# Attention's end: square with bias out of PSUM, the norm's bound behind the root, the last division on VectorE, the second norm turned in halves, late mats behind tile two

**Profile.** One profiled execution on the slowest core, in us unless ns is written; L12 is line 12 of the kernel. 1 busy time (PEld: TensorE's weight loads), 2 busy tenths in 40 slices (PEclk: granted clock), 3 DMA queues, 4 the chain that ended last, 5 costly groups with the idle time before them and its releaser, 6 DMA issues.

```text
span 174.4 us, 3136 instructions; the slowest of 8 cores (172.7 to 174.4 us)
## 1 busy us (share of the span) xinstructions
PE 144.2 (83%) x837; PEld 111.4 (64%) x837; DVE 113.0 (65%) x214; ACT 91.1 (52%) x251; POOL 87.1 (50%) x95
## 2 busy tenths in 40 slices
PE   0199877995997499799999999995998797999850
PEld 0198776983885188557776887351678645888730
DVE  0008645869999989974999971459886452454452
ACT  1115546769997459965774600128667633144701
POOL 7914039932488799999799990222447000000000
PEclk9999999999699969999999999999699999999998
DMA  4799999999300200000000000399999900000001
GB/s 108 220 308 332 291 310 320 285 351 219 89 0 0 60 6 2 0 4 0 0 0 0 4 2 0 112 309 319 277 338 249 359 2 4 0 0 0 0 0 60
DMA packets 6752, 21.53 MB, mean 123 GB/s; under 512 B 3248, under 2 KB 3504, under 8 KB 5840
## 3 DMA queue, kind: packets, MB, share of 16 engines
q1 hardware_dynamic: 5152, 10.23, 20.5%
q0 software_dynamic: 864, 11.01, 20.0%
q10 hardware_dynamic: 720, 0.09, 0.4%
HBM read 21.07 MB, written 0.26 MB: 122 GB/s over the span
## 4 chain that ended last, share of the span: by engine, by line
PE 67%; DVE 13%; issue 6%; ACT 6%; DMA 4%; POOL 2%; DVEq 0%; SPq 0%; ACTq 0%; POOLq 0%
PE bank L1059 9%; PE bank L1276 8%; PE bank L1034 7%; PE bank L973 4%; PE bank L1068 4%; PE bank L1126 4%; PE bank L1230 4%; DMA win<-in_w_in 4%; DVE state L744 3%; PE bank L1014 3%; PE bank L1297 3%; PE bank L993 3%; PE bank L1216 3%; PE bank L1208 3%; PE bank L1258 2%
## 5 line engine op out<-in xcount | busy, mean ns | idle before, releaser
L368 POOL TENSOR_TENSOR prod<-state,c_all 128x512 f32<-128x512 f32 x31 | 40.4, 1318 | 11.3 <-DVE state L744 11.3
L497 ACT ACTIVATE decay<-dt,neg_a 128x126 f32<-128x126 f32 x128 | 39.0, 388 | 7.5 <-DVE state L744 6.9
L744 DVE TENSOR_TENSOR_SCAN state<-decay,bank 128x512 f32<-128x512 f32 x32 | 37.9, 1207 | 2.6 <-PE bank L1034 2.3
L1059 PEld LDWEIGHTS bank<-prod,ident 128*128 128x128 f32 x168 | 21.5, 200 | 1.8 <-issue 1.5
L1059 PE MATMUL bank<-prod,ident 128*128 128x128 f32 x168 | 22.5, 283 | 0.0
L1034 PE MATMUL bank<-diag_hi,du_t 128*128 128x512 f32 x32 | 16.9, 528 | 4.4 <-DVE state L744 3.0
L973 PE MATMUL bank<-xt,win 128*128 128x128 f32 x64 | 10.0, 326 | 7.9 <-DMA win<-in_w_in 7.9
L665 DVE SCALAR_TENSOR_TENSOR xs<-bank,cw,xs 128x126 f32<-128x126 f32 (+2 forms) x24 | 6.9, 341 | 14.0 <-ACT xs L440 13.4
L375 POOL TENSOR_TENSOR prod<-prod 128x512 f32<-128x512 f32 x11 | 14.3, 1296 | 1.6
L973 PEld LDWEIGHTS bank<-xt,win 128*128 128x128 f32 x64 | 9.6, 239 | 7.9 <-issue 7.9
L1034 PE MATMUL bank<-diag_lo,du_t 128*128 128x512 f32 x32 | 13.1, 409 | 0.0
(11 more groups left out here) (167 smaller groups left out, 294.9 us busy)
## 6 DMA issues: line engine op xcount, KB each, us to landing
win<-in_w_in SPq DMA_DIRECT2D x8, 512.0 KB, 11.6
gw<-in_gate_w POOLq DMA_DIRECT2D x2, 1792.0 KB, 17.9
uw<-in_up_w POOLq DMA_DIRECT2D x2, 1792.0 KB, 13.7
dw<-in_down_w POOLq DMA_DIRECT2D x2, 1792.0 KB, 21.2
wout<-in_w_out SPq DMA_DIRECT2D x1, 2048.0 KB, 16.6
gs_bc<-in_gate_s SPq DMA_DIRECT2D x1, 896.0 KB, 15.6
c<-in_ctx SPq DMA_DIRECT2D x4, 128.0 KB, 3.7
xt<-in_x_t SPq DMA_DIRECT2D x1, 256.0 KB, 3.1
```

Of the source, the lines that this page charges most:

```text
L368: pool.tensor_tensor(prod[:, q % PRING, :, b * L:(b + 1) * L], state[:, u % SRING, :, :], c_all[:, h * GH:(h + 1) * GH, b * L:(b + 1) * L] ...
L497: ins = act.activation(decay[:, q % DRING, :, n, 1:L], dt[:, d, :].rearrange("p (b l) -> p b l", b=BC)[:, :, 1:L], ACT.Exp, scale=neg_a[:, ...
L744: dve.tensor_tensor_scan(state[:, u % SRING, :, :].rearrange("p n l -> p (n l)"), decay[:, q % DRING, b, :, :].rearrange("p n l -> p (n l) ...
L1059: mm = pe.matmul(to, ident[:, :], prod[:, q % PRING, n, :], start=False, stop=(h == NH - 1 and n == left - 1))
```

**Starting point.**

| | us |
|---|---|
| median of 3 runs | 176.88 |
| the profiled execution, its own time | 175.91 |
| its span on the slowest core (core 1) | 174.4 |
| PE busy | 144.2 |
| DVE busy | 113.0 |
| ACT busy | 91.1 |
| POOL busy | 87.1 |

**Reference program.**

```python
x = layernorm(x + ssm(x))                        # 16 x 64 tokens of width 512
# cross attention; for each of the two batch rows of a core, q and k, v are [64 (dim) x 512]
qh = softmax(Wq q, axis=-2) * SCALE              # 8 heads of 64, over the head's channels
kh = softmax(Wk k, axis=-1)
context = einsum("bhdn,bhen->bhde", kh, vh)
out = einsum("bcn,oc->bon", einsum("bhde,bhdn->bhen", context, qh), Wo) + bo
norm = maximum(sqrt(sum(out * out, axis=1)), 1e-12)
x = layernorm(x + out / norm * g * sqrt(64))
h = silu(x @ gate_w.T) * (x @ up_w.T)            # 512 -> 1792
x = layernorm(x + h @ down_w.T)
```

**Patch.** The square is taken from PSUM with the bias, ahead of the copy that carries the bias. The bound of the squared norm (VectorE) is gone: the logarithm reads PSUM with a tiny bias, and the bound on the inverse root stands inside the residual's first operation. Tile 7's division is on VectorE. The second layer norm, its turn and its split into high and low parts are done in two halves of 256 columns, in two PSUM banks. The late mats come one step later on TensorE, VectorE and ScalarE. WARM goes from 5 to 3.

```diff
--- before.py
+++ after.py
@@ -37,9 +37,11 @@
 LAG, GATED_LAG, OUT_LAG, OUT_FIRST = 3, 2, 3, 20
 HALVED = range(2, DUOS - 3)
 GATED = 4
-WARM = 5
+WARM = 3
+X2_HALVES = [slice(0, 256), slice(256, 512)]
 LN_EPS, RMS_EPS = 1e-5, 1e-6
 NORM_SCALE = 2.0 ** 20
+RN_MOST, TINY = 1e12 / 2.0 ** 10, 1e-30
 EXP_MOST, EXP_TOP = 2.0 ** 120, 80.0
 LOG_EXP = "natural_log_exp_and_others"
 
...
@@ -171,6 +173,7 @@
         r3, y3 = sb("r3", [P, H]), sb("y3", [P, H])
 
         q_ps = [bank[0], bank[1], bank[4]]
+        x2t_ps = [prep_ps, att_ps[0]]
 
 
         names = (["xt", "cw", "cb", "bdt", "dsk", "a", "wx", "wdt", "wk", "wv", "wo", "wq", "bo", "gain", "us", "wout",
...
...
@@ -404,7 +408,7 @@
             pool.wait_ge(att_full, len(ATT))
             load_ffn("dw", dw, down_w)
 
-            for t in range(TILES):
+            for t in range(TILES - 1):
 
                 pool.wait_ge(qr_done, t + 1)
                 if t >= 2:
@@ -585,14 +589,13 @@
                 to = slice(c * P, (c + 1) * P)
                 if c == 0:
                     need(act, "bo")
+                act.activation(usq[:, to], att_ps[c % 2][:, 0:P], ACT.Square, bias=bo_sb[:, :]).then_inc(usq_done, 1)
                 act.activation(u2[:, to], att_ps[c % 2][:, 0:P], ACT.Identity, bias=bo_sb[:, :]).then_inc(u2_done, 1)
-                act.wait_ge(u2_done, c + 1)
-                act.activation(usq[:, to], u2[:, to], ACT.Square).then_inc(usq_done, 1)
 
             def inverse_norm(c):
                 to = slice(c * P, (c + 1) * P)
-                act.wait_ge(bound_done, c + 1)
-                act.activation(rn[:, to], rn[:, to], ACT.Ln, scale=NORM_SCALE).then_inc(norm_log, 1)
+                act.wait_ge(norm_full, c + 1)
+                act.activation(rn[:, to], prep_ps[:, to], ACT.Ln, bias=tiny[:, :], scale=NORM_SCALE).then_inc(norm_log, 1)
                 act.wait_ge(norm_log, c + 1)
                 act.activation(rn[:, to], rn[:, to], ACT.Exp, scale=-0.5).then_inc(norm_root, 1)
 
@@ -612,8 +615,8 @@
                     queries_by_channel(t - 4)
                 if t < TILES:
                     exp_queries(t)
-                if 1 <= t <= 2:
-                    late_mat(t - 1)
+                if 2 <= t <= 3:
+                    late_mat(t - 2)
                 if 6 <= t < TILES + 6 and t % BC == 0:
                     attention_out((t - 6) // BC)
                 if t >= 9 and t % BC == 1:
@@ -621,9 +624,10 @@
             inverse_norm(KC - 1)
             inverse_root(rstd[:, :], mv[:, 1:2], eps_ln[:, :], 1)
             act.preload_act_table_set("silu_and_others")
-            act.wait_ge(x2t_full, 1)
-            act.activation(x2t_hi[:, :, :], prep_ps[:, :].rearrange("p (c t) -> p c t", c=KC),
-                           ACT.Copy).then_inc(x2t_hi_done, 1)
+            for h, some in enumerate(X2_HALVES):
+                act.wait_ge(x2t_full, h + 1)
+                act.activation(x2t_hi[:, 2 * h:2 * h + 2, :], x2t_ps[h][:, some].rearrange("p (c t) -> p c t", c=2),
+                               ACT.Copy).then_inc(x2t_hi_done, 1)
 
             def ffn_silu(n):
                 w = FGROUPS[n][1]
@@ -879,18 +883,24 @@
                     dve.wait_ge(q_norm, t - 1)
                 dve.reciprocal(qr[:, t % 2, :], qz[:, t % 2, :]).then_inc(qr_done, 1)
 
-            def bound_norm(c):
-                dve.wait_ge(norm_full, c + 1)
-                dve.tensor_scalar(rn[:, c * P:(c + 1) * P], prep_ps[:, c * P:(c + 1) * P], 1e-24, None,
-                                  ALU.max).then_inc(bound_done, 1)
+            def last_queries():
+                t = TILES - 1
+                dve.wait_ge(qr_done, TILES)
+                dve.wait_ge(eq_t_full, t - 1)
+                dve.tensor_tensor(
+                    eq[:, t % 2, :].rearrange("p (h d) -> p h d", h=HEADS),
+                    xq[:, t % QRING, :].rearrange("p (h d) -> p h d", h=HEADS),
+                    qr[:, t % 2, :].unsqueeze(2).to_broadcast([P, HEADS, DH]), ALU.mult).then_inc(q_last, 1)
 
             def residual_x2(c):
                 to = slice(c * P, (c + 1) * P)
                 dve.wait_ge(norm_root, c + 1)
-                dve.scalar_tensor_tensor(out=u2[:, to], in0=u2[:, to], scalar=g8[:, 0:1], in1=rn[:, to],
-                                         op0=ALU.mult, op1=ALU.mult).then_inc(u2_step, 1)
+                dve.wait_ge(u2_done, c + 1)
+                dve.scalar_tensor_tensor(out=u2[:, to], in0=rn[:, to], scalar=RN_MOST, in1=u2[:, to],
+                                         op0=ALU.min, op1=ALU.mult).then_inc(u2_step, 1)
                 dve.wait_ge(u2_step, c + 1)
-                dve.tensor_tensor(u2[:, to], u2[:, to], x1[:, to], ALU.add).then_inc(u2_sum, 1)
+                dve.scalar_tensor_tensor(out=u2[:, to], in0=u2[:, to], scalar=g8[:, 0:1], in1=x1[:, to],
+                                         op0=ALU.mult, op1=ALU.add).then_inc(u2_sum, 1)
                 dve.wait_ge(u2_sum, c + 1)
                 return dve.bn_stats(bn[:, c, :], u2[:, to])
 
@@ -898,27 +908,29 @@
             for t in range(TILES + 7):
                 if t < TILES:
                     query_maxima(t)
-                if t == 0:
-
-                    for c in range(2):
-                        keys("mat", BC - 1, c)
                 if 2 <= t < TILES + 2:
                     query_sums(t - 2)
                 if t < TILES:
                     subtract_maxima(t)
+                if t == 1:
+
+                    for c in range(2):
+                        keys("mat", BC - 1, c)
                 if 2 <= t < TILES + 2:
                     invert_sums(t - 2)
-                if t >= 8 and t % BC == 0:
-                    bound_norm((t - 8) // BC)
+                if t == TILES + 1:
+                    last_queries()
                 if t >= 10 and t % BC == 0:
                     residual_x2((t - 10) // BC)
             residual_x2(KC - 1).then_inc(ln_step, 1)
             dve.wait_ge(ln_step, 3)
             dve.bn_aggr(mv[:, :], bn[:, :, :].rearrange("p c k -> p (c k)")).then_inc(ln_step, 1)
-            layernorm(1, u2[:, :], u2[:, :], x2_done)
-            dve.wait_ge(x2t_hi_done, 1)
-            dve.tensor_tensor(x2t_lo[:, :, :], prep_ps[:, :].rearrange("p (c t) -> p c t", c=KC),
-                              x2t_hi[:, :, :].bitcast(F32), ALU.subtract).then_inc(x2t_lo_done, 1)
+            for h, some in enumerate(X2_HALVES):
+                layernorm(1, u2[:, some], u2[:, some], x2_done)
+            for h, some in enumerate(X2_HALVES):
+                dve.wait_ge(x2t_hi_done, h + 1)
+                dve.tensor_tensor(x2t_lo[:, 2 * h:2 * h + 2, :], x2t_ps[h][:, some].rearrange("p (c t) -> p c t", c=2),
+                                  x2t_hi[:, 2 * h:2 * h + 2, :].bitcast(F32), ALU.subtract).then_inc(x2t_lo_done, 1)
             need(dve, "gs", "ds", "us")
 
             def gate_scaled(n):
@@ -1209,7 +1221,10 @@
                           start=True, stop=True).then_inc(q_full, 1)
 
             def queries_by_channel(t):
-                pe.wait_ge(q_norm, t + 1)
+                if t < TILES - 1:
+                    pe.wait_ge(q_norm, t + 1)
+                else:
+                    pe.wait_ge(q_last, 1)
                 if t >= 2:
                     pe.wait_ge(eq_t_done, t - 1)
                 for k in range(KC):
@@ -1234,7 +1249,7 @@
             def norms(c):
                 pe.wait_ge(usq_done, c + 1)
                 if c > 0:
-                    pe.wait_ge(bound_done, c)
+                    pe.wait_ge(norm_log, c)
                 pe.matmul(prep_ps[:, c * P:(c + 1) * P], blocks[:, :], usq[:, c * P:(c + 1) * P],
                           start=True, stop=True).then_inc(norm_full, 1)
 
@@ -1256,10 +1271,11 @@
             pe.wait_ge(q_sub, TILES)
             for _ in range(WARM):
                 pe.matmul(down_ps[:, :], ones[:, :], x1[:, :], start=True, stop=True)
-            pe.wait_ge(x2_done, 1)
-            for k in range(KC):
-                mm = pe.transpose(prep_ps[:, k * P:(k + 1) * P], u2[:, k * P:(k + 1) * P], ident[:, :])
-            mm.then_inc(x2t_full, 1)
+            for h in range(len(X2_HALVES)):
+                pe.wait_ge(x2_done, h + 1)
+                for k in (2 * h, 2 * h + 1):
+                    mm = pe.transpose(x2t_ps[h][:, k * P:(k + 1) * P], u2[:, k * P:(k + 1) * P], ident[:, :])
+                mm.then_inc(x2t_full, 1)
 
             def gate_and_up(n):
                 f0, w = FGROUPS[n]
@@ -1270,9 +1286,9 @@
                     if n >= 2:
                         pe.wait_ge(free, n - 1)
                     for part in (x2t_hi, x2t_lo):
-                        if n == 0 and weights is gw:
-                            pe.wait_ge(x2t_hi_done if part is x2t_hi else x2t_lo_done, 1)
                         for k in range(KC):
+                            if n == 0 and weights is gw and k % 2 == 0:
+                                pe.wait_ge(x2t_hi_done if part is x2t_hi else x2t_lo_done, k // 2 + 1)
```

(7 more changed lines are left out.)

**Estimate beforehand.** It took the tail chain from last attention product to first gate matmul, and the query softmax (VectorE, then TensorE), as bounds; 0.2 + 0.4 + 0.2 = 0.8 us off gave 176.1 us; predicted 176.2, range 175.1 to 177.8.

**Effect.** The edit cost 1.4% of the run time.

The changed kernel takes 179.55 us (median of 5 runs, 178.47 to 180.81) against 176.9 us before. The ratio is 1.0143, with a 95% interval of 1.01 to 1.0186: slower by 1.4%, above the range of the prediction. The profiled execution took 179.41 us, its span on the slowest core is 177.9 us.

The account below looks back on a forecast made before the run.

Parts of the forecast that it names:

- hold nothing up: Tail, ahead of the second turn: three warming matmuls end near 142.1 instead of 144.23 and delay nothing; no cost counted.
- side case: TensorE idling before turn and gate matmuls lowers the clock to 0.50: 1.5 to 1.7 us, 177.7 us; two chances in five.
- The work stays, only its waits go: 0.2 us: Query softmax: moving the late mats lets VectorE subtract tile 0's maxima at once, saving 0.2 us of waits.
- The bound gone and the square earlier, 0.2 us: Tail: last norm about 0.4 us earlier, but the last residual queues behind group 2's on VectorE, so 0.2 us saved.
- The halves and the table load, 0.44 us: Tail, before the gate matmuls: halves allow an earlier, shorter first copy, but ScalarE's 1.28 us table load limits the gain to 0.44 us.
- The last division on VectorE, 0: Query softmax: moving the last division to VectorE gains 0, since TensorE is packed by then.

**Why the prediction was wrong.**

The prediction was 176.2 us (its sum gave 176.1), 0.7 us under the kernel before, with 177.8 as the upper end; the kernel took 179.55, a ratio of 1.0143 (1.01 to 1.0186). That the time would stay within 2% held.

The main cause is the cut from five warming matmuls to three. On the kernel before, that cut alone costs 1.0% (ratio 1.0101, 1.0067 to 1.0136). On the changed kernel, five warming matmuls again bring the ratio from 1.0143 to 1.0022. With three, TensorE idles 1.65 us ahead of the turn and 0.44 us ahead of the gate matmuls; for 3.4 us, to 151 us of the span, the granted clock of core 1 is then 0.50, 1.2 GHz instead of 2.4, and the way from the first gate matmul to the end takes 27.6 us instead of 26.15. In the Trainium skill ("TensorE: Matmul & The Clock Gate", Part 1: The HAM clock gate) a monitor sets the array's clock gate, to half or to full rate, by how busy the array has been recently; the traces agree on the two rates: full windows show 0.50 or 1.00, and only windows with a change in them lie between.

Point by point:

- **The two warming matmuls "hold nothing up".** This is the step that failed: the sum took their removal at nothing, and left its price to a side case with two chances in five. Nothing does wait for them, but put back they are worth 1.2 points of the 1.4%. The side case had the mechanism right: it named this clock, its place and its price, 1.5 to 1.7 us, where 1.4 to 1.5 was measured. Its chance of two in five was too low as far as these executions show, and it did not weigh that the slowest of eight cores sets the time. In the profiled execution three of eight cores had the low clock, the slowest among them; in the kernel before with three warming matmuls it was seven of eight. Even with this cost the forecast said 177.7, for two more costs were missing in the sum.
- **"The work stays, only its waits go: 0.2 us" for the late mats.** The first turn did gain, and more: moved alone, they bring it 0.45 us forward. But on ScalarE the second late mat now stands ahead of the copy of the first turned tile, and TensorE waits for that copy, 0.93 to 0.97 us on undisturbed cores (those with no low clock in the loop), in a stretch where it had idled over 2 us just before. So on these cores the first attention product comes 10.9 us behind the first query matmul, where it was 10.2. Some cores then keep the clock of 0.50 for 6.8 us instead of 3.4 or none, which costs them 2.1 to 2.4 us between the first product and the last norm. Moved alone the late mats make the kernel before slower by 0.66% (ratio 1.0066, 1.0033 to 1.0098); put back, with the bound and the five matmuls also back, they bring the ratio from 1.0021 to 0.9968. Such 6.8 us stretches stood on one, two, four, one and none of eight cores in the five profiled executions with the late mats at their new place, and on none in the three with them at the old one. That the wait for the copy is what lengthens the low clock is read from the rows; no run tried the wait by itself. I followed only VectorE's list and not ScalarE's.
- **The bound gone and the square earlier, 0.2 us.** The bound's removal moved TensorE's wait from VectorE's bound to ScalarE's logarithm of the group before. ScalarE does that logarithm only after the next group's square and bias and a copy, so TensorE, working in order, stood in front of the last products and the last norm. From the first product to the last norm the undisturbed cores took 15.4 us instead of 14.6; with the bound put back they took 14.0. In the tail next to nothing was gained: the last norm came 1.12 us behind the last product, as before, and the inverse root ended 4.01 us behind the norm instead of 4.07. With the bound put back the norm came 0.41 us earlier, as the prediction had it for the square, but 0.32 us of that were lost again ahead of the inverse root (4.39 us behind the norm): VectorE did the bound of the last group later behind its norm (0.92 us instead of 0.57), and why was not tried. So the term was worth 0.05 to 0.1 us in the tail, and a loop 0.9 us longer stood against it. In the time this part is not resolved: putting the bound back gave 1.0101 instead of 1.0143 with three warming matmuls (the intervals overlap) and 1.0021 instead of 1.0022 with five. In the profiled execution of that last kernel four cores had the 6.8 us stretch, so what the undisturbed cores gained did not reach the slowest.
- **The halves and the table load, 0.44 us.** Right: from the end of the inverse root to the first gate matmul it went from 2.27 to 1.84 us, and the copy began when the table load ended. The Trainium skill ("ScalarE: Activation LUTs", What ACT_TABLE_LOAD costs) states about 1283 ns for such a load, and about 1380 ns more for a drain at each switch; the trace has 1.28 us for the load and no such drain, as the load starts 0.02 us behind the inverse root and the copy 0.01 us behind the load.
- **The last division on VectorE, 0.** No run isolates it; in the changed kernel the last turn started 2 us after that division had ended, behind TensorE's other work.

Taken alone, the parts come to 1.0% for the matmuls and 0.66% for the late mats, less 0.3% gained by what is left: 1.4%, the measured size. Part of that agreement is luck, as each ratio is known to 0.2 to 0.4 points, the bound's part is not in the sum, and each execution is as slow as its slowest core, so that it matters which core loses where.

**What to carry to other kernels.**

Filler matmuls ahead of a wait are part of the path: count TensorE's idle time with and without them, and price a lower clock on the stretch behind, before cutting any. A cost that falls on a core by chance is much more likely in the kernel's time, which the slowest of eight cores sets. When an operation is taken out, look at who waited for it: the wait goes to the next operation, perhaps on an engine whose in-order list is full just then; the same holds for work moved back in a list, where the copy behind it is what the others wait for.

**What the runs showed of the hardware.**

- In the attention loop and at the gate matmuls the low clock came in stretches of 3.4 us or of 6.8 us, nothing between, and differently on the cores of one execution: in the changed kernel with the bound and the five warming matmuls put back, two cores had none in the loop, two one of 3.4, four one of 6.8. Which idle time decides between them was not separated.
- At the gate matmuls the low clock came on three of eight cores when TensorE had idled 1.64 us ahead of the turn (the changed kernel), on seven with 1.83 us (the kernel before with three warming matmuls) and on all eight with 2.02 us (the changed kernel with the bound put back). In the five kernels in which it idled 0.3 us or less there, no core had it. Between the turn and the gate matmuls it idled 0.84 us in the kernel before and its variants, and 0.6 us or less in the others. Each is one profiled execution.
- Leaving work out made a kernel 1% slower: two matmuls fewer, whose result nothing reads.
- GpSimd started its first division 0.44 to 0.46 us behind the reciprocal in the changed kernel and in every variant of it, and 0.15 us behind in the kernel before and in both its variants; this takes back 0.3 of the 0.45 us that the late mats gain there. The changed kernel differs in GpSimd's list by one memset and by one tile less in the loop; the cause was not tried.
